# A graph attention layer on one core: the softmax exponential taken of the turned scores, a new order of the walk's stages, and an output staged tile by tile

### What is the reference?

```python
att   = einsum('ehd,ed->eh', k, q.sum(axis=1)) / SQRT_DK     # k, q, v: typed projections with time embeddings
att   = seg_softmax(att, col, n)      # exp(att - max over the node's edges) / sum
att_i = seg_softmax(att_i, row, n)
agg = segment_sum([v * att, e0], col, n) + segment_sum([v_i * att_i, e0], row, n)
h = concatenate([agg, agg], axis=1)
o = typed_linear(h, Wa, ba, node_type)          # Wa: (19, 512, 256)
y = o + x
yn = (y - mean(y)) / sqrt(var(y) + 1e-5)
out = layernorm(x + yn * gamma[node_type] + beta[node_type])
```

### Which lines change?

In both walks the scores are turned once (as before, for the maximum). The exponential is now taken by ScalarE of the turned scores, four instructions with the running maximum as bias, and TensorE turns the weights back; ScalarE copies them out. Before, TensorE copied the unturned scores by an identity matmul and subtracted the maximum with a second set of matmuls, and one exponential followed. The stages get a new order and new lags; in the walk forth gathers and scatters alternate, and one of the four sines becomes a copy in a stage of its own.

```diff
-                def hold_scores(it, j, k):
-                    nc.tensor.matmul(tp_ps[:]..., ident[:], masked[j][:]..., start=True, stop=False)
-                def take_tops(it, j, k):
-                    pe.wait_ge(S["topped"], k + 1)
-                    for t in range(QT):
-                        mm = nc.tensor.matmul(tp_ps[:, t, :], tops[:, now:now + 1].broadcast_to([P, P]), less_ident[:], ...)
+                def turn_weights(it, j, k):
+                    pe.wait_ge(S["weight_t_done"], k + 1)
+                    wait(pe, S["weight_done"], k)
+                    for t in range(QT):
+                        mm = nc.tensor.transpose(wt_ps[:, t, :], weight_t[:, t, :], ident[:])
...
-                    loop(pe, [(find_blocks, 3), (sums, 0), (turn_scores, 1), (hold_scores, 1), (expand(0), 3),
-                              (expand(1), 3), (take_tops, 1), (expand(2), 3), (expand(3), 3), (distances, 4),
-                              (records, 4)])
+                    loop(pe, [(turn_weights, 0), (turn_scores, 1), (find_blocks, 3), (expand(0), 3), (sums, 0),
+                              (expand(1), 3), (expand(2), 3), (expand(3), 3), (distances, 5), (records, 5)])
-                    loop(pe, [(sums, 0), (turn_scores, 1), (hold_scores, 1), (take_tops, 1)])
+                    loop(pe, [(turn_weights, 0), (turn_scores, 1), (sums, 0)])
...
-                    nc.scalar.activation(weight[j][:], tp_ps[:], ACT.Exp, scale=SCALE)
+                    for t in range(QT):
+                        ins = nc.scalar.activation(weight_t[:, t, :], st_ps[:, t, :], ACT.Exp, scale=SCALE,
+                                                   bias=less_top[j][:, t:t + 1])
+                def copy_weights(it, j, k):
+                    nc.scalar.copy(weight[:], wt_ps[:])
-                    nc.scalar.activation(e_gaps(kvr[j]), pair[...].broadcast_to([P, QT, 2, TD]), ACT.Sin, scale=-TWO_PI)
+                def fill_gaps(it, j, k):
+                    act.wait_ge(kv_in[j], 16 * QT * it + 16 * QT)
+                    nc.scalar.copy(e_gaps(kvr[j]), epad[j][...].broadcast_to([P, QT, 2, TD]))
-                    loop(act, [(round_turns, 3), (sines, 2), (copy_row(0), 3), (window_far, 2), (copy_row(1), 3),
-                               (keep_factor, 1), (weights, 1), (copy_row(2), 3), (copy_row(3), 3)])
+                    loop(act, [(copy_weights, 0), (round_turns, 4), (sines, 3), (window_far, 2), (copy_row(0), 3),
+                               (fill_gaps, 2), (keep_factor, 1), (weights, 1), (copy_row(1), 3),
+                               (copy_row(2), 3), (copy_row(3), 3)])
...
-                    loop(dve, [(target_hot, 3), (indices, 3), *top_chain, (fractions, 3), (window_hot, 3),
-                               (same_window, 0), (sum_queries, 2), (scores_forth, 2), (accumulate, 0),
-                               (scores_back, 2), (mask_scores, 2)])
+                    loop(dve, [*top_chain, (target_hot, 4), (fractions, 4), (window_hot, 3), (same_window, 0),
+                               (accumulate, 0), (indices, 4), (sum_queries, 2), (scores_forth, 2),
+                               (scores_back, 2), (mask_scores, 2)])
-                    loop(dve, [(windows, 3), (window_hot, 3), *top_chain, (same_window, 0), (mask_scores, 2),
-                               (accumulate, 0)])
+                    loop(dve, [(windows, 2), (window_hot, 2), *top_chain, (same_window, 0), (accumulate, 0),
+                               (mask_scores, 2)])
-                    loop(pool, [(scatter, 1), (gather, 3)])
+                    loop(pool, [(f(t), lag) for t in range(QT) for f, lag in ((gather, 3), (scatter, 1))])
-                    loop(sp, [(load, 5), (flush, 0)])
+                    loop(sp, [(load, 6), (flush, 0)])
```

```diff
 # prepare
+                    sp.dma_start(w_both[h][:], Wa[t].rearrange("(c k) n -> k c n", k=P)).then_inc(wkv_in[h], 16)
+                    sp.dma_start(w_sums[t].rearrange("(c k) n -> k c n", k=P), w_both[h][:, 0:KC, :]).then_inc(...)
+                sp.dma_start(agg_table[0:N, D:2 * D], x).then_inc(filled, 16)
 # prepare, GpSimd, ahead of the scatter of the node slots
+                for t in range(T):
+                    pool.wait_ge(wkv_in[t % 2], 48 * (t // 2) + 48)
+                    nc.gpsimd.tensor_tensor(w_both[t % 2][:, 0:KC, :], ..., w_both[t % 2][:, KC:2 * KC, :], ALU.add)
 # output
-                        sp.dma_start(wa[h][:], Wa[at(t)].rearrange("o (c k) n -> k (o c) n", k=P))
-                        sp.dma_start(bias[h][:], ba[at(t), :])
-                        for c in range(2 * KC):
-                            mm = nc.tensor.matmul(y_ps[g], aggT[g][:, c % KC, :], wa[h][:, c, :], ...)
+                    for c in range(KC):
+                        mm = nc.tensor.matmul(y_ps[j][:, 0:D], aggT[j][:, c, :], w_out[:, c, at(types[0]), :], ...)
-                gather(agg, agg_table, ...); gather(xg, x, ...)       # two gathers a tile, groups of four
+                    nc.gpsimd.indirect_dma_start(ax[j][:], None, agg_table, ...)     # one gather a tile, 512 wide
+                loop(pe, [(find_type, 4), (turn_sums, 5), (project, 4)])
+                loop(act, [(final, 1), (copy, 5), (take_root(1), 2), (take_root(0), 3)])
+                loop(dve, [(third, 1), (second, 2), (first, 3)])
```

More of the change, by code:

```diff
@@ L708, in _ @@
                     dve.wait_ge(wq_in[h], 16 * (t // 2) + 16)
-                    wait(dve, wall_stored[h], 16 * (t // 2))
+                    wait(dve, wall_stored[h], 32 * (t // 2))
                     for a in range(2):
@@ L994, in attend @@
             flushed = [keep_sem(f"flushed{j}") for j in range(UN)]
-        READY = 21 if forth else 7
+        READY = 21 if forth else 6
         def loop(eng, order):
@@ L1091, in _ @@
                     nc.gpsimd.memset(round_up[:], ROUND).then_inc(S["ready"], 1)
-                    nc.gpsimd.memset(epad[:], 0.0).then_inc(S["ready"], 1)
+                    for j in range(2):
+                        nc.gpsimd.memset(epad[j][:], 0.0).then_inc(S["ready"], 1)
                     for j in range(UN):
@@ L1422, in drops, with less_tops @@
                                             ).then_inc(S["dropped"], 1)
+                def less_tops(it, j, k):
+                    dve.wait_ge(S["topped"], k + 1)
+                    wait(dve, S["weight_t_done"], k - 1)
+                    now = QT * j
+                    nc.vector.tensor_scalar(less_top[j][:], tops[:, now + 1:now + 1 + QT], -SCALE, None, ALU.mult
+                                            ).then_inc(S["less_done"], 1)
                 def same_window(it, j, k):
@@ L1481, in _ @@
+                dve.wait_ge(inverted, 2)
+                nc.vector.reciprocal(inv[:], inv[:]).then_inc(inverted, 1)
+                dve.wait_ge(inverted, 3)
+                for b, (w0, w1) in enumerate(cuts):
+                    scale(nc.vector, acc0, 0, w0, w1).then_inc(scaled_0, 1)
+                    dve.wait_ge(scaled_0, b + 1)
+                    dve.wait_ge(scaled_1, b + 1)
                     nc.vector.tensor_tensor(acc0[:, w0:w1, 0:DK], acc0[:, w0:w1, 0:DK], acc1[:, w0:w1, 0:DK],
@@ L1482, in _ @@
                                             ALU.add).then_inc(agg_ready, 1)
+            @block.gpsimd
+            def _(pool):
+                pool.wait_ge(inverted, 3)
+                for b, (w0, w1) in enumerate(cuts):
+                    scale(nc.gpsimd, acc1, 1, w0, w1).then_inc(scaled_1, 1)
+                    nc.gpsimd.tensor_tensor(time1[:, w0:w1, :], time1[:, w0:w1, :], acc0[0:WIN, w0:w1, HW:AW],
+                                            ALU.add).then_inc(time_ready, 1)
             @block.sync
@@ L1522, in output @@
-        y_ps = [y_banks[g // 2][:, (g % 2) * D:(g % 2 + 1) * D] for g in range(G)]
-        wa_in = [sem("wa_in0"), sem("wa_in1")]
-        gb_in = [sem(f"gb_in{g}") for g in range(G)]
-        agg_in = [sem(f"oagg_in{g}") for g in range(G)]
-        xg_in = [sem(f"oxg_in{g}") for g in range(G)]
-        stored = [sem(f"out_stored{g}") for g in range(G)]
-        turned, turned_sb, y_mm = sem("agg_turned"), sem("agg_turned_sb"), sem("y_mm")
-        y_read, gb_read, x_read = sem("y_read"), sem("gb_read"), sem("x_read")
@@ L1531, in output, with sb, carve @@
-        var_ready, root_ready, norm, res_ready = sem("var_ready"), sem("root_ready"), sem("norm"), sem("res_ready")
-        eps_set = sem("eps_set")
-        GROUPS = NN // G
+        UO = 4
+        def sb(name, shape, dt):
+            return ctx.enter_context(nc.sbuf_tensor(name, shape, dt))
+        room, used = acc0[:].rearrange("p n c -> p (n c)"), [0]
+        def carve(depth, *shape):
+            size = int(np.prod(shape))
+            copies = []
+            for n in range(depth):
+                copies.append(room[:, used[0]:used[0] + size])
+                used[0] += size
+                if len(shape) == 2:
+                    copies[n] = copies[n].rearrange("p (a b) -> p a b", a=shape[0])
```

(197 more changed lines are left out.)

273 lines of the change are left out of this document (96 added, 177 removed).

### What does the profiler show before the change?

One profiled execution on the slowest core, in us unless ns is written; L12 is line 12 of the kernel. 1 busy time (PEld: TensorE's weight loads), 2 busy tenths in 40 slices (PEclk: granted clock), 3 DMA queues, 4 the chain that ended last, 5 costly groups with the idle time before them and its releaser, 6 DMA issues. The chain is left out here.

```text
span 5965.3 us, 146983 instructions
## 1 busy us (share of the span) xinstructions
PE 4085.0 (68%) x32940; PEld 2554.9 (43%) x32941; DVE 4070.1 (68%) x13452; ACT 2134.5 (36%) x4605; POOL 2993.3 (50%) x4343
## 2 busy tenths in 40 slices
PE   0377757777777777777777777756666666663665
PEld 0233324444444454444444454434444444442333
DVE  3667757777777777777777777746666666774444
ACT  1001105555555555555555555511111111220110
POOL 3112217777777777777777777622222222232433
PEclk9779987887778878887878877778888888995666
DMA  7123344444444444444444444433333333335654
GB/s 138 48 75 113 112 143 139 141 137 140 138 137 137 137 138 136 134 135 138 134 131 131 132 134 97 90 90 95 95 95 97 96 95 95 108 95 129 157 162 117
DMA packets 505371, 714.43 MB, mean 120 GB/s; under 512 B 155936, under 2 KB 421245, under 8 KB 505188
## 3 DMA queue, kind: packets, MB, share of 16 engines
q0 software_dynamic: 128320, 390.85, 22.8%
q1 hardware_dynamic: 376993, 322.95, 20.0%
HBM read 524.39 MB, written 222.57 MB: 125 GB/s over the span
## 5 line engine op out<-in xcount | busy, mean ns | idle before, releaser
L1106 POOL DMA_INDIRECT kvr<-node_rows,rowb x976 | 1205.8, 1235 | 339.2 <-issue 296.1
L1115 POOL DMA_INDIRECT back_rows<-rowb x976 | 986.7, 1011 | 500.4 <-issue 274.1
L1169 PE MATMUL e_ps<-table,hot_t 128*128 x1952 | 1015.2, 651 | 131.3 <-issue 130.4
L1192 PEld LDWEIGHTS tp_ps<-less_ident,tops 128*128 128x128 f32 x3904 | 537.9, 204 | 629.7 <-DVE tops L1409 508.9
L1127 POOL COPY acc<-accq 128x57 f32 x976 | 230.6, 236 | 1081.4 <-DVE accq L1446 954.9
L1192 PE MATMUL tp_ps<-less_ident,tops 128*128 128x128 f32 x3904 | 574.2, 293 | 272.7 <-DVE tops L1409 272.1
L1184 PE MATMUL tp_ps<-masked,ident 128*128 128x512 f32 x976 | 739.0, 851 | 0.0
L1238 ACT ACT_TABLE_LOAD x243 | 311.8, 1283 | 1171.9 <-DMA kvr<-node_rows,rowb 639.9
L1169 PEld LDWEIGHTS e_ps<-table,hot_t 128*128 128x128 f32 x1952 | 447.1, 242 | 643.8 <-issue 641.0
L1179 PE MATMUL st_ps<-ident,masked 128*128 128x128 f32 x1952 | 442.0, 367 | 251.3 <-DVE masked L1347 251.1
L1442 DVE SCALAR_TENSOR_TENSOR accq<-accq,keepf,av_ps 128x57 f32<-128x57 f32 x1952 | 504.0, 258 | 2.0 <-PE av_ps L1208 1.6
(11 more groups left out here) (264 smaller groups left out, 7658.4 us busy)
## 6 DMA issues: line engine op xcount, KB each, us to landing
rowb<-back_rows SPq DMA_DIRECT2D x976, 132.5 KB
acc_slots<-accq SPq DMA_DIRECT2D x244, 178.0 KB, 2.7
wa<-in_L_gnn_Wa_dram SPq DMA_DIRECT2D x68, 512.0 KB
w<-weights_all SPq DMA_DIRECT2D x68, 479.0 KB
rT<-etime SPq DMA_DIRECT2D x976, 3.5 KB
kvr<-node_rows,rowb POOLq DMA_INDIRECT x976
back_rows<-rowb POOLq DMA_INDIRECT x976
table<-node_rows SPq DMA_DIRECT2D x2, 5463.5 KB, 29.2
```

The lines of the kernel that those rows point to most:

```text
L1106: nc.gpsimd.indirect_dma_start(kvr[j][:, t, 0:ROWT], None, node_rows, bass.IndirectOffsetOnAxis(rowb[j][:, t, ROWB - 1:ROWB].bitcast(I32), ...
L1115: nc.gpsimd.indirect_dma_start(back_rows, bass.IndirectOffsetOnAxis(rowb[j][:, t, ROWB:ROWB + 1].bitcast(I32), 0), rowb[j][:, t, VOFF:ROWB ...
L1169: nc.tensor.matmul(e_ps[tile % 2][:, 0:2 * PART], hot_t[j][:, tile, :], table[:, at(blocks[tile]), :].rearrange("p o k -> p (o k)"), start ...
L1192: mm = nc.tensor.matmul(tp_ps[:, t, :], tops[:, now:now + 1].broadcast_to([P, P]), less_ident[:], start=False, stop=True, skip_group_check ...
```

### How fast was the old version?

| | |
|---|---|
| median of 3 runs | 5968.11 us (5961.43 to 5977.68) |
| the profiled execution | 5967.07 us, span 5965.3 us, mean granted clock 0.813 |
| PE busy, weight loads | 4085.0 us (68%), 2554.9 us (43%) |
| VectorE busy | 4070.1 us (68%) |
| ScalarE busy | 2134.5 us (36%) |
| GpSimd busy | 2993.3 us (50%) |
| moved by DMA | 714.43 MB, mean 120 GB/s |

### What did the forecast say?

Limits by stage: GpSimd in the walk forth, SyncE's queue in the walk back, DMA in preparation, VectorE in the changed output. 5968 - 165 - 155 + 70 = 5718, so 5720 us, range 5610 to 5830.

### What happened to the run time?

The kernel now needs 6.1% more time.

The changed kernel takes 6332.35 us (6331.57 to 6334.71, 4 runs) against 5965.68 us: 1.0612 times the time before, 95% interval 1.0593 to 1.063. The prediction was 5720 us, so not only the size but the direction was wrong. The mean granted clock of TensorE is 0.705 where it was 0.813.

The account below looks back on a forecast made before the run.

Parts of the forecast that it names:

- GpSimd is the limit of the walk forth, and a round falls from 12.2 to about 11.5 us, 165 us less: Walk forth: GpSimd's issue bounds it; alternation and larger lags remove most of its 65 us wait, some 165 us over 244 rounds.
- VectorE, with a wait for the turned scores, comes close to that length too: Walk forth: VectorE, waiting at each round's start, nears about 11.5 us a round, so little more is to be had.
- The turned exponential as the way to slower: Walk forth: ScalarE copies and turning back serialise engines, round 12.8 us (+146), about 6080 us in all; slower overall chance 0.05.
- The walk back is held by SyncE's queue and stays: Walk back: SyncE's four loads start every 6.02 us, list unchanged, so the lighter TensorE brings about nothing.
- Preparation: 21 MB more at the full rate of 285 GB/s, 70 us: Preparation: 14.6 MB of output weights and a 6.4 MB copy of x are waited for in full, about 70 us more.
- Output: 6.8 us a tile become about 4.4, held by VectorE, 155 us less: Output: pipelined tiles with half the bytes, held by VectorE's 3.1 us busy plus dependent gaps, some 155 us less.

### Why was the prediction wrong?

The change makes the kernel slower because in the walk forth TensorE's four register reads of block numbers now stand between the turning of the scores and the first expansion and sums, on the chain that sets the round. From 2000 to 3000 us VectorE waited 2.8 us in every round for those sums, and a round of the walk forth grew from 12.18 to 14.13 us. With those reads alone moved ahead of the turning the kernel takes 5781.0 us instead of 6332; with them made twice it takes 6982.2 us. The 551 us of the move are more than the whole loss of 367 us: the rest of the change is a gain.

- *GpSimd is the limit of the walk forth, and a round falls from 12.2 to about 11.5 us, 165 us less.* This is the step that failed. GpSimd was nearly full before (busy 742 and between issues 193 of 1000 us), and I took the fullest engine for the limit that would remain. The new order made a ring instead, in which each engine has slack and yet waits in every round: VectorE's masked scores, the turning 1.1 us, the reads, the expansion, the sums, the accumulation, and VectorE's remaining list. That ring had no place in the prediction. A round came to 14.13 us, and GpSimd idled 313 us of 1000 ahead of its scatters, 159 before. With GpSimd's old list alone put back the time was 6339.6 us, so its order did not matter.
- *VectorE, with a wait for the turned scores, comes close to that length too.* The wait for the scores was there (0.9 us a round), but I left out the second one, for the sums, which the diff shows: `accumulate` moved ahead of the forward scores, `find_blocks`, which headed TensorE's list, moved behind the wait for the masked scores, and `sums` moved behind the turning and `expand(0)`. It took 2.8 us a round. With the accumulation alone put back behind the forward scores the kernel took 6116.7 us, 216 us less: VectorE then waited 2.4 us a round for ScalarE, whose list waits for the same expansion. I had read the list for what each stage computes; `find_blocks` has no matmul, and so no busy time, but in one round of the trace its four reads kept TensorE without a matmul for 2.36 us. The Trainium skill, Perfetto Trace Analysis, section Sequencer Loop, says that engine instructions are pushed to a queue while the sequencer itself starts executing a control instruction. The trace agrees: in that round the reads begin at 2501.6 us beside the turning's matmuls, and no matmul starts until 2504.92. With the reads alone put ahead of the turning a round took 11.89 us, near the forecast 11.5, with VectorE busy 828 of 1000 us.
- *The turned exponential as the way to slower.* The strongest rival that I named, about 6080 us, was that the turning back of the weights and ScalarE's extra copies put the engines in series. The time came out slower than that, and by another way. With the order of all engines in the walk forth put back and the turned exponential kept the kernel took 5817.4 us, a round of 12.05 against 12.18 us before. The exponential was harmless; the order was not, though VectorE and TensorE did come into series, through the reads.
- *The walk back is held by SyncE's queue and stays.* Right for most of it: the walk took 1456.4 us instead of 1433.6, and the four loads still start 6.03 us apart, as against 6.02. Timeline of SyncE's queue after:

```profile
5005.58 1.88 SPq L1071 DMA_DIRECT2D rowb<-back_rows  x4
5008.34 0.35 SPq L1080 DMA_DIRECT2D acc<-acc_slots  x1
5011.61 1.88 SPq L1071 DMA_DIRECT2D rowb<-back_rows  x4
```

  The 23 us more come, as far as the trace shows, from the last 48 rounds, which have no refill: 160 us held 264 copies of GpSimd before, eight a round, so 4.85 us a round; after, 304 copies took 200 us, 5.26 us a round, and 48 times the difference of 0.41 are 20 us. That was not tested by a run.
- *Preparation: 21 MB more at the full rate of 285 GB/s, 70 us.* It took 990.5 us instead of 891.5, 99 more. That the added bytes are waited for was right: VectorE waited 75.2 us for the query weights before and 175.7 us after. The size was short. The output weights added are 14.9 MB (19 times 512 and 256 KB), not 14.6, which matters little; the rate matters more. The stretch ran at 237 GB/s with the DMA 73% busy, and 21 MB at that rate are 89 us. SyncE's queue also stood 30.82 us at the issue right behind the copy of x, so the weights of the second type were asked for at 118.22 us instead of 83.02, 35 us later, where 6.4 MB at 285 GB/s would be 22. Why the DMA was no longer full is open; no run tests it.
- *Output: 6.8 us a tile become about 4.4, held by VectorE, 155 us less.* It took 291.6 us instead of 526.5, 235 less. The mechanism was right: a tile takes about 4.0 us, VectorE is busy 220 of 291 us and waits for another engine at length only once, 30.1 us for the first tile. The size was short: 4.4 us a tile was near, but I set it against the 465 us of the stretch that I had read, where the whole stage had taken 526.5 us, 7.7 us a tile. From those 465 us, 68 tiles at 4.4 us would also have been 166 us less, not 155.
- *The clock* does not explain the loss. From 2000 to 3000 us its mean was 0.81 before and 0.74 after, and it rose to 0.79 with the reads moved, with the same matmuls: still below the kernel before, and yet a round was shorter than there (11.89 against 12.18 us). What slower matmuls add to a round was not measured by itself. In the walk back the mean fell from 0.85 (3900 to 5450 us) to 0.56 (4500 to 5500 us) and the rounds with a refill stayed at 6.03 us against 6.02 us.

### What carries over to other kernels?

When stages are reordered, write down for each wait of the busiest engine what the other engine has in its list between the event that starts it and the result that is waited for, and count the entries without busy time too, register reads above all. A read belongs where the engine waits anyway, as ahead of the wait for the scores here, which was worth 551 us of 6332. The work of the fullest engine is only a lower bound of the round; a closed chain can be longer, as here through VectorE and TensorE, busy 697 and 643 of 1000 us.
